# A fused attention and expert kernel: SP's queue in the first slots, routing in parts, and the tile table of the first segment in slot 15

## The chip, the cores and the metric

One Trainium2 chip, one core of it. The metric is the device time of one execution in microseconds; the time of a version is the median of its runs. The profile is of one execution, and its own time stands beside its span below.

## The reference

Input x is [4, 512, 128]. Per batch a modulation vector is made from `silu(c) @ wmod`, and then:

```python
h = _layernorm(x) * (1 + ca) + sa
x = x + ga * attn(h)            # 16 heads of 8, causal softmax, Wo, layer norm
h = _layernorm(x) * (1 + cb) + sb
x = x + gb * moe(h)             # 8 experts of 128 -> 512 -> 128, gelu, top 2 of 8, layer norm
```

The expert part computes `logits = (h @ gate_w + gate_b) / 0.9`, keeps the two largest of the eight, takes the softmax over these two, and adds the two experts' outputs with those weights.

## The kernel before, in words

**Attention.** The 4 batches x 4 groups of four heads are 16 slots, g = 0 to 15 (b = g // 4, q = g % 4; "the second slot" is g = 1, "slot 15" is g = 14). In each, ten steps u = 0 to 9 compute score units on TensorE (line 812, PSUM tile S), which ScalarE exponentiates (line 1162, tile probs) and GpSimd masks (line 527, `select(g, n)`, n = 0 to 4, behind two units each). The value matmuls of slot g - 1 (line 829) are issued in steps 3 and 7 of slot g. The row maxima that the softmax subtracts are made two slots ahead: "fills" (line 794, tile X, three banks in turn) are scores whose row maxima VectorE takes (line 1303, `max_fill`). In step 2 TensorE transposes the 16 maxima of the next slot (line 802, tile M) and in step 3 VectorE's `max_split` (lines 1312 and 1314) writes them to max_out. SP then copies them with two DMAs into two rows of qx (`max_rows`, line 344), and the first score unit of that slot waits for them (line 806).

The PSUM bank M is shared, in program order, by all side work: the turn of x, project_q, project_k and project_v of the next batch (in slots with q = 0), heads and their division (q = 1, lines 839 and 1322 to 1325), the output projection (q = 2, lines 855 and 857), and the logits (q = 3). project_q waits for max_split of the same slot; project_k waits for q_low, project_v for k_low or for `rank_read`.

**SP's queue** is in program order, and so is what it waits for. In slot g it does, in this order: load(g + 3), the q and k rows of a later slot (one kx DMA, four qx DMAs, lines 357 and 360); max_rows(g + 1); for q = 0 the saves of the next batch's projections (line 351); in slot 0 `load_rest` (x of batch 2, four gain and shift broadcasts, four small bias loads, gate_b, Wo, gate_w, a broadcast of b2, x of batch 3); and `clear`, a copy of 516 KB of zeros into a region of x_rows (line 371). `load(4)` waits until the saved rows are in memory. The gains are first used by GpSimd's gate_scale(0) in slot 2, the bias rows by its halves() in slot 3, late_in by line 853 in slot 6, x of batch 2 in slot 3 and x of batch 3 in slot 7.

**Routing.** The logits of batch b are there at the end of slot 4b + 7. In slot 4b + 8 (b = 0 and 1, so in slots 8 and 12) VectorE chooses the experts: `choose_first` in step 0, `choose_second` in step 1, `sum_up` in step 2, each behind the fills of its step; every instruction in them waits for the one before (`then`). TensorE makes the ranks in step 8 (`ranks`), and in step 9 VectorE's `find_places` turns them into row numbers (`rank_read` after line 1412, `slots_set` after line 1417). After batch 1 `make_table(0)` follows at once: eleven small instructions (lines 1422 to 1434) that give each of the 23 tiles of the segment its expert and rows. The table is first read after slot 15's step 7. For batch 2 all of this runs in slot 15, and for batch 3 beside the expert tiles.

**Scatters.** In slots 9 and 13 GpSimd, behind its first mask, puts the batch's rows into x_rows with eight indirect DMAs (`put_rows`, line 602), each for 128 rows and one of the two choices.

**The expert part** runs 46 tiles of 128 rows: SP loads a tile, TensorE turns it and makes the two products, ScalarE the gelu, VectorE the copies and the bias, GpSimd scatters the result; the last batch's attention end is done beside them.

Of the kernel before, what the change touches and what calls it, by code (L numbers as in the profile page):

```python
# [10 lines left out]
ALU = mybir.AluOpType  # L11
# [3 lines left out]
P = 128  # L15
# [10 lines left out]
def build(nc, x, wq, bq, wk, bk, wv, bv, wo, bo, gamma, beta, gate_w, gate_b, w1, b1, w2, b2,  # L26
# [78 lines left out]
    with ExitStack() as ctx:  # L105
# [210 lines left out]
        def _(sp):  # L316
# [56 lines left out]
            def load_rest():  # L373
                load_x(2)
                for dst, src in ((gam_all, gamma), (bet_all, beta), (lng_all, ln_g), (lnb_all, ln_b)):
                    sp.dma_start(dst[:], row(src)).then_inc(bcast_in, 16)

                for t in range(TT):
                    sp.dma_start(bo_raw[:, C * t:C * (t + 1)], bo.rearrange("(o n) -> o n", o=1).to_broadcast([2, C])).then_inc(bias_in, 16)
# [4 lines left out]
                load_x(3)  # L384
# [3 lines left out]
            for g in range(G):  # L388
                b = g // QUADS
                if g >= 1 and g + 3 < G:  # L390
# [4 lines left out]
                if g + 1 < G:  # L395
                    max_rows(g + 1)
                if g % QUADS == 0 and b + 1 < B:
                    save(b + 1)
                if g == 0:
                    load_rest()  # L400
# [50 lines left out]
        def _(pool):  # L451
# [142 lines left out]
            def put_rows(b):  # L594
                s = b // SB
                pool.wait_ge(slots_set, b + 1)
                pool.wait_ge(h2_row, 3 * (b + 1))
                if b % SB == 0:
                    pool.wait_ge(zero_in[s], 16 * (E + 1))
                for k in range(CHOICES):  # L600
                    for t in range(TT):
# [21 lines left out]
            def slot(g):  # L623
                b, q = g // QUADS, g % QUADS
                e = b - 1
                for n in range(NS):
# [28 lines left out]
                    if b >= 2 and q == 1 and n == 0:  # L655
                        put_rows(b - 2)
# [589 lines left out]
        def _(dve):  # L1246
# [121 lines left out]
            def chosen(b, src, n, k):  # L1368
                at = slice(TT * b, TT * (b + 1))
                sel = sels[:, k].rearrange("p e n -> p n e")  # L1370
                then(dve.tensor_tensor(tmp, src, spread(top[:, n, at]), ALU.is_ge))
                then(dve.tensor_tensor(tmp, tmp, order[:].unsqueeze(1).to_broadcast([P, TT, E]), ALU.mult))
                then(dve.tensor_reduce(top[:, n + 1, at], tmp, AX.X, ALU.max))
                then(dve.tensor_tensor(sel, tmp, spread(top[:, n + 1, at]), ALU.is_ge))

            def choose_first(b):
                at = slice(TT * b, TT * (b + 1))
                dve.wait_ge(lg_set, b + 1)
                then(dve.tensor_scalar(lg, logits[:, at, :], 1.0 / TEMP, None, ALU.mult))
                then(dve.tensor_reduce(top[:, 0, at], lg, AX.X, ALU.max))  # L1380
                dve.wait_ge(order_set, E)
                chosen(b, lg, 0, 0)

            def choose_second(b):
                at = slice(TT * b, TT * (b + 1))
                sel1 = sels[:, 0].rearrange("p e n -> p n e")
                then(dve.scalar_tensor_tensor(out=rest, in0=sel1, scalar=LOWEST, in1=lg, op0=ALU.mult, op1=ALU.add))
# [314 lines left out]
```

## Time and profile before

| | |
|---|---|
| runs | 424.46 us median of 3 (422.67 to 426.99) |
| profiled execution | 431.24 us, span 429.5 us |
| busy, share of the span | TensorE 74%, VectorE 61%, GpSimd 49%, ScalarE 47% |
| the sixteen attention slots | from 35.96 us to about 267 us |
| the expert part | to the end |

Read it so: the share of busy time is a mean over two very different parts, and in the attention part the slots differ by the side work that they carry. The rows further down therefore go slot by slot. TensorE's clock has two levels, 2.4 GHz (1.00 in the rows) and 1.2 GHz (0.50).

### The profile page before, as it was taken

What the parts mean: (1) busy time and instruction counts of PE and PEld (TensorE: products, weight loads), DVE (VectorE), ACT (ScalarE), POOL (GpSimd) and SP (SyncE); (2) the same over time, 40 slices, a digit from 0 to 9 for tenths busy, and PEclk for the clock granted to TensorE, in tenths of its full rate; (3) what the DMA queues carried; (4) which work ended last, traced back from release to release, by engine and by line L of the source; (5) the groups of instructions that cost most, each with busy time, mean ns of one, the idle gap of its engine ahead of it and who ended that gap; (6) DMA issues with size and microseconds to landing.
All of it is one profiled execution on the core that took longest, in us unless ns stands there. A gap on an engine that the chain in (4) does not pass through costs nothing.

```text
span 429.5 us, 8259 instructions
## 1 busy us (share of the span) xinstructions
PE 317.6 (74%) x2117; PEld 236.5 (55%) x2117; DVE 261.6 (61%) x1094; ACT 202.9 (47%) x480; POOL 211.2 (49%) x287
## 2 busy tenths in 40 slices
PE   3676894988898877988757663898886698888500
PEld 2344572655564644656425332598876597887500
DVE  6585873786679676777875227266575255665242
ACT  3262453675457744567335632455543243664331
POOL 7455133773327414755356424553676636655422
PEclk9996896999999699998889957899898798988855
DMA  6701187344998627333000001211111233211131
GB/s 142 111 1 52 39 197 244 95 150 118 283 280 261 201 76 235 90 100 100 2 26 27 2 2 50 63 56 45 40 44 43 77 95 98 71 43 46 61 98 49
DMA packets 34727, 40.92 MB, mean 95 GB/s; under 512 B 4955, under 2 KB 25738, under 8 KB 34410
## 3 DMA queue, kind: packets, MB, share of 16 engines
q1 hardware_dynamic: 31970, 34.86, 28.9%
q0 software_dynamic: 2496, 5.13, 3.7%
q10 hardware_dynamic: 216, 0.41, 0.4%
q8 instruction: 18, 0.29, 0.3%
q14 instruction: 27, 0.22, 0.2%
HBM read 27.13 MB, written 21.98 MB: 114 GB/s over the span
## 4 chain that ended last, share of the span: by engine, by line
PE 42%; DVE 22%; issue 11%; POOL 8%; DMA 6%; ACT 5%; SPq 3%; DVEq 1%; POOLq 0%; ACTq 0%
PE X L980 8%; PE S L992 7%; PE O L829 6%; PE S L812 5%; DVE junk L1303 5%; PE X L794 5%; POOL qx L504 2%; PE M L839 2%; DVE stats_e L1256 2%; DMA probs<-x_rows 1%; POOL x_rows L602 1%; ACT probs L1162 1%; DVEq L1561 1%; DMA qx<-max_out 1%; PE M L870 1%
## 5 line engine op out<-in xcount | busy, mean ns | idle before, releaser
L1303 DVE CUSTOM_DVE_ANT_0 junk<-X,mask 128x512 f32<-128x512 f32 (+3 forms) x256 | 113.6, 486 | 53.6 <-PE X L794 53.1
L1162 ACT ACTIVATE probs<-S 128x512 f32<-128x512 f32 x160 | 90.7, 604 | 84.6 <-PE S L812 84.5
L527 POOL TENSOR_SCALAR_AFFINE_SELECT probs<-probs 128x512 f32<-128x512 f32 (+1 forms) x80 | 44.3, 560 | 112.2 <-ACT probs L1162 109.4
L812 PE MATMUL S<-qx,kx 128*128 128x512 f32 (+3 forms) x256 | 82.2, 388 | 14.1 <-DMA qx<-max_out 5.9
L794 PE MATMUL X<-kx,qx 126*128 126x512 f32 (+3 forms) x256 | 76.4, 358 | 9.1 <-DVE maxes L1303 5.5
L1205 ACT ACTIVATE probs<-X,b_cols 128x128 f32<-128x128 f32 x184 | 52.3, 368 | 54.3 <-PE X L980 54.1
L980 PE MATMUL X<-probs 128*128 128x128 f32 x368 | 56.4, 302 | 19.4 <-DVE probs L1564 14.1
L670 POOL DMA_INDIRECT y_rows<-probs,put_to x46 | 45.9, 998 | 43.2 <-DVE probs L1571 36.1
L980 PEld LDWEIGHTS X<-probs 128*128 128x128 f32 x368 | 50.6, 213 | 22.3 <-DVE probs L1564 21.5
L794 PEld LDWEIGHTS X<-kx,qx 126*128 126x128 f32 x256 | 50.6, 208 | 21.8 <-DVE maxes L1303 13.8
L812 PEld LDWEIGHTS S<-qx,kx 128*128 128x128 f32 x256 | 44.1, 201 | 33.5 <-issue 12.1
L992 PE MATMUL S<-w2s,probs 128*128 x368 | 55.5, 299 | 1.5 <-issue 0.9
L992 PEld LDWEIGHTS S<-w2s,probs 128*128 128x128 f32 x368 | 50.4, 212 | 2.9 <-issue 2.6
L829 PE MATMUL O<-probs,v_pad 128*32 128x256 f32 (+3 forms) x512 | 45.6, 480 | 0.0
L602 POOL DMA_INDIRECT x_rows<-h_row,slot_i x32 | 31.1, 973 | 12.8 <-issue 9.3
L1564 DVE COPY probs<-w1s 128x512 f32 x46 | 24.9, 541 | 19.7 <-issue 9.6
L1571 DVE TENSOR_TENSOR probs<-S,w1s 128x128 f32<-128x128 f32 x46 | 13.2, 288 | 23.5 <-PE S L992 23.4
L829 PEld LDWEIGHTS O<-probs,v_pad 128*32 128x32 f32 x512 | 13.8, 117 | 21.3 <-issue 18.4
L1303 DVE DVE_READ_ACCUMULATOR2_ANT maxes<- 128x1 f32 x256 | 20.9, 82 | 0.0
L1557 DVE COPY probs<-O 128x128 f32<-128x128 f32 x23 | 6.5, 284 | 14.3 <-PE O L972 14.3
L504 POOL CAST qx<-probs 32x512 fp32r<-32x512 f32 x16 | 9.7, 606 | 10.7 <-DVE probs L1281 7.8
L1115 ACT ACTIVATE o_spread<-O 128x512 f32<-128x512 f32 x16 | 9.6, 598 | 10.8 <-PE O L829 10.8
(231 smaller groups left out, 399.2 us busy)
## 6 DMA issues: line engine op xcount, KB each, us to landing
x_rows<-x_rows SPq DMA_DIRECT2D x17, 516.0 KB, 4.8
kx<-k_rows SPq DMA_DIRECT2D x12, 256.0 KB, 3.9
qx<-q_rows SPq DMA_DIRECT2D x48, 64.0 KB, 3.1
probs<-x_rows SPq DMA_DIRECT2D x46, 64.5 KB, 1.9
q_rows<-q_out SPq DMA_DIRECT2D x9, 256.0 KB, 3.0
k_rows<-k_out SPq DMA_DIRECT2D x9, 256.0 KB, 3.0
w1s<-in_L_ffn_w SPq DMA_DIRECT2D x2, 1024.0 KB, 8.4
w2s<-in_L_ffn_w SPq DMA_DIRECT2D x4, 512.0 KB, 10.3
```

The lines of the kernel that those rows point to most:

```text
L527: pool.affine_select(out=v, in_=v, compare_op=ALU.is_ge, fill=0.0, base=0, pattern=pattern, channel_multiplier=-1).then_inc(masked, 1)
L602: pool.indirect_dma_start(out=x_rows[s][:, :], out_offset=bass.IndirectOffsetOnAxis(ap=slot_i[:, b, k, t:t + 1], axis=0), in_=h_row[:, k, ...
L670: pool.indirect_dma_start(out=y_rows[:, :], out_offset=bass.IndirectOffsetOnAxis(ap=put_to[:, j:j + 1], axis=0), in_=yt[:, j % YR, :], in_ ...
L794: mm = pe.matmul(X[:, f % 3, col:col + P * (tile + 1)], qx[0:MAX_ROW, r, head, tile * P:(tile + 1) * P], kx[0:MAX_ROW, r, 0:P * (tile + 1) ...
L812: mm = pe.matmul(S[:, (NU * g + u) % 3, col:col + T - P * ch], kx[:, g % RING, ch * P:(ch + 1) * P], qx[:, g % RING, head, ch * P:T], star ...
L829: mm = pe.matmul(O[32 * j:32 * j + 32, ch * P:T], v_pad[:, b % 2, ch, 4 * q + j, :], probs[:, g % 2, at:at + T - P * ch], start=(n == 0), ...
L980: mm = pe.matmul(H1(j)[:, k * P:(k + 1) * P], w1_now[:, j % 2, k * P:(k + 1) * P], x_t[:, j % 2, :], start=True, stop=True, skip_group_che ...
L992: mm = pe.matmul(Y(j), g_t[:, j % 2, k * P:(k + 1) * P], w2s[:, ds(e * (FC * C) + k * C, C)], start=(k == 0), stop=(k == FC - 1))
L1162: act.activation(probs[:, g % 2, u * 512:(u + 1) * 512], S[:, (NU * g + u) % 3], ACT.Exp, scale=SCALE).then_inc(exps, 1)
L1205: act.activation(g_t[:, j % 2, at], H1(j)[:, at], ACT.Gelu, bias=b1_cols[:, ds(e * FC + k)]).then_inc(gelu_set, 1)
L1303: dve.tensor_tensor_reduce(out=junk[:, k % 2, 0:width], in0=X[:, f % 3, col:col + width], in1=mask[:, T - width:T], scale=1.0, scalar=LOWE ...
L1564: dve.tensor_copy(w1_now[:, j % 2, :], w1s[:, ds(at, F)]).then_inc(w1_set, 1)
```

## The change

The order of SP's queue changes in slots 0 to 3: max_rows(2) stands ahead of load(4) in slot 1, and load_rest is split into x of batch 2 (slot 0), the four gain and shift broadcasts (slot 1), the small loads and b2 (slot 2) and x of batch 3 (slot 3). `choose_first` and `choose_second` are cut into six parts, one in each of the steps 0 to 5, and sum_up moves from step 2 to step 6. The last three instructions of find_places become `place_rows`, done in step 0 of the slot after. make_table(0) moves from the end of slot 12 to step 0 of slot 14. put_rows issues two scatters behind each of the first four masks, token tile by token tile, and no longer eight behind the first. The last batches (slot 15 and beside the tiles) do the same instructions at the same places as before.

```diff
@@ -370,34 +370,41 @@
-            def load_rest():
-                load_x(2)
+            def load_gains():
                 for dst, src in ((gam_all, gamma), (bet_all, beta), (lng_all, ln_g), (lnb_all, ln_b)):
                     sp.dma_start(dst[:], row(src)).then_inc(bcast_in, 16)
 
+            def load_late():
                 for t in range(TT):
...
-                load_x(3)
...
+                if g == 1:
+                    max_rows(2)
                 if g >= 1 and g + 3 < G:
...
                     load(g + 3)
-                if g + 1 < G:
+                if g + 1 < G and g != 1:
                     max_rows(g + 1)
...
                 if g == 0:
-                    load_rest()
+                    load_x(2)
+                if g == 1:
+                    load_gains()
+                if g == 2:
+                    load_late()
+                if g == 3:
+                    load_x(3)
@@ -591,14 +598,15 @@
-            def put_rows(b):
+            def put_rows(b, tiles=range(TT)):
...
-                for k in range(CHOICES):
-                    for t in range(TT):
+                for t in tiles:
+                    for k in range(CHOICES):
...
@@ -652,8 +660,8 @@
-                    if b >= 2 and q == 1 and n == 0:
-                        put_rows(b - 2)
+                    if b >= 2 and q == 1 and n < TT:
+                        put_rows(b - 2, (n,))
@@ -1365,29 +1373,37 @@
-            def chosen(b, src, n, k):
+            def chosen(b, src, n, k, half):
...
+                if half == 0:
+                    then(dve.tensor_tensor(tmp, src, spread(top[:, n, at]), ALU.is_ge))
+                    then(dve.tensor_tensor(tmp, tmp, order[:].unsqueeze(1).to_broadcast([P, TT, E]), ALU.mult))
+                else:
+                    then(dve.tensor_reduce(top[:, n + 1, at], tmp, AX.X, ALU.max))
+                    then(dve.tensor_tensor(sel, tmp, spread(top[:, n + 1, at]), ALU.is_ge))
...
+            def choose(b, part):
...
@@ -1412,6 +1428,8 @@
                 dve.sem_inc(rank_read, 1)
+
+            def place_rows(b):
                 then(dve.tensor_tensor(placed[:], sels[:], place[:].unsqueeze(1).to_broadcast([P, CHOICES, E, TT]), ALU.mult))
...
@@ -1451,16 +1469,12 @@
             def route(b, u, bank):
-                if u == 0:
-                    choose_first(b)
-                elif u == 1:
-                    choose_second(b)
-                elif u == 2:
+                if u < 6:
+                    choose(b, u)
+                elif u == 6:
                     sum_up(b)
                 elif u == 9:
                     find_places(b, bank)
-                    if b % SB == SB - 1:
-                        make_table(b // SB)
...
                     if q == 0 and b >= SB:
                         route(b - SB, u, M[:])
+                    if q == 1 and b >= SB and u == 0:
+                        place_rows(b - SB)
+                    if (g, u) == (G - 2, 0):
+                        make_table(0)
```

## Rows read from the trace of the kernel before

**Rows 1.** Busy time by stage: slots 4, 8, 9, 12, 13 (header: the columns).

```profile
core 0: us, PE busy (x) PEld busy (x) DVE busy (x) ACT busy (x) POOL busy (x), PEclk, DMA share, GB/s
...
93.02:106.11 13.09, 11.68 (x83) 7.41 (x82) 9.61 (x42) 8.87 (x17) 5.66 (x28) 1.00 0.47 146
...
145.31:163.02 17.71, 14.13 (x85) 9.15 (x85) 13.73 (x57) 8.06 (x14) 6.28 (x9) 0.87 0.32 96
163.02:176.56 13.54, 11.19 (x89) 7.44 (x87) 9.18 (x41) 6.77 (x12) 8.38 (x10) 1.00 0.61 187
...
200.82:215.24 14.42, 12.20 (x71) 7.57 (x70) 11.83 (x48) 5.71 (x11) 6.29 (x9) 0.76 0.09 32
215.24:233.50 18.26, 12.55 (x87) 7.79 (x86) 13.33 (x63) 6.74 (x13) 11.97 (x15) 0.91 0.10 31
```

**Rows 2.** Timeline of TensorE: start, us, instruction, idle before; starts of slots 1, 2.

```profile
55.09 0.48 PE L812 MATMUL S<-qx,kx 128*128 128x512 f32 x1
...
57.24 1.71 PE L829 MATMUL O<-probs,v_pad 128*32 128x512 f32 x16
...
71.30 0.79 PE L812 MATMUL S<-qx,kx 128*128 128x512 f32 x1 [5.85 <-DMA qx<-max_out]
...
75.02 1.39 PE L829 MATMUL O<-probs,v_pad 128*32 128x512 f32 x12
```

**Rows 3.** Busy time by stage, one microsecond early in slot 2.

```profile
72.00:73.00 1.00, 1.00 (x4) 0.81 (x3) 0.45 (x1) 0.62 (x2) 0.00 (x0) 0.50 0.50 148
```

**Rows 4.** Timeline of VectorE, slot 1: the end of max_split.

```profile
58.60 0.28 DVE L1314 SCALAR_TENSOR_TENSOR max_out<-M,max_out 16x128 fp32r<-16x128 f32 x1
```

**Rows 5.** Timeline of SP's DMA issues, slots 0 to 1.

```profile
56.00 0.59 SPq L320 DMA_DIRECT2D xs<-in_L_attn_x  x1
...
62.47 0.61 SPq L371 DMA_DIRECT2D x_rows<-x_rows  x1
63.22 0.49 SPq L357 DMA_DIRECT2D kx<-k_rows  x1
63.75 2.17 SPq L360 DMA_DIRECT2D qx<-q_rows  x4
65.96 1.20 SPq L344 DMA_DIRECT2D qx<-max_out  x2
```

**Rows 6.** Time to landing: line 371 issued at 62.47; line 360, 67 to 72.

```profile
DMA to landing us min/median/max: 6.6/6.6/6.6
...
DMA to landing us min/median/max: 4.0/4.1/4.1
```

**Rows 7.** TensorE's waits in slot 8: total, times, longest.

```profile
PE M L760 <- DVE max_out L1314: 1.6, 1, 1.6
```

**Rows 8.** TensorE's waits in slot 12.

```profile
PE X L794 <- DVE maxes L1303: 2.2, 3, 1.2
```

**Rows 9.** Timelines of VectorE and GpSimd, slot 12.

```profile
202.98 1.02 DVE L1371 TENSOR_TENSOR pick<-pick,top 128x32 f32<-128x32 f32 x1
...
202.76 2.44 POOL L588 TENSOR_TENSOR h_row<-h_row,h_shift 128x512 f32<-128x512 f32 x2
```

**Rows 10.** Timeline of VectorE, start of slot 13: placing and table.

```profile
216.56 0.23 DVE L1415 TENSOR_TENSOR placed<-sels,place 128x64 f32<-128x64 f32 x1
...
217.21 0.20 DVE L1422 TENSOR_REDUCE n_tiles<-full 1x8 f32<-1x64 f32 x1
...
219.95 0.17 DVE L1434 TENSOR_SCALAR owner_i<-owner 1x23 int32<-1x23 f32 x1
```

**Rows 11.** TensorE's waits in slot 13.

```profile
PE M L802 <- DVE late L1325: 3.8, 1, 3.8
```

**Rows 12.** Timelines of VectorE and TensorE, slot 14.

```profile
235.62 0.28 DVE L1312 TENSOR_SCALAR max_out<-M 16x128 fp32r<-16x128 f32 x1 [1.90 <-PE M L802]
...
237.87 0.49 PE L855 MATMUL M<-bo_two,two_ones 2*128 2x512 f32 x1
...
241.02 0.97 PE L812 MATMUL S<-qx,kx 128*128 128x256 f32 x5
```

**Rows 13.** Timeline of GpSimd, slot 13: the first of eight scatters.

```profile
218.87 1.08 POOL L602 DMA_INDIRECT x_rows<-h_row,slot_i  x1 [0.25 <-issue]
```

More of the change, by code:

```diff
@@ L591, in h2_rows_of @@
                 number_rows(b)
-            def put_rows(b):
+            def put_rows(b, tiles=range(TT)):
                 s = b // SB
[L596 to L599, printed above, removed]
-                for k in range(CHOICES):
-                    for t in range(TT):
+                if 0 in tiles:
+                    pool.wait_ge(slots_set, b + 1)
+                    pool.wait_ge(h2_row, 3 * (b + 1))
+                    if b % SB == 0:
+                        pool.wait_ge(zero_in[s], 16 * (E + 1))
+                for t in tiles:
+                    for k in range(CHOICES):
                         pool.indirect_dma_start(out=x_rows[s][:, :], out_offset=bass.IndirectOffsetOnAxis(ap=slot_i[:, b, k, t:t + 1], axis=0),
@@ L1366, in _ @@
             lg, rest, tmp = (pick[:, n] for n in range(3))
-            def chosen(b, src, n, k):
+            def chosen(b, src, n, k, half):
                 at = slice(TT * b, TT * (b + 1))
                 sel = sels[:, k].rearrange("p e n -> p n e")
[L1371 to L1374, printed above, removed]
@@ L1385, in choose_second @@
+            def choose(b, part):
                 at = slice(TT * b, TT * (b + 1))
                 sel1 = sels[:, 0].rearrange("p e n -> p n e")
-                then(dve.scalar_tensor_tensor(out=rest, in0=sel1, scalar=LOWEST, in1=lg, op0=ALU.mult, op1=ALU.add))
-                then(dve.tensor_reduce(top[:, 2, at], rest, AX.X, ALU.max))
-                dve.tensor_tensor(top[:, 4, at], top[:, 2, at], top[:, 0, at], ALU.subtract).then_inc(below_set, 1)
-                chosen(b, rest, 2, 1)
+                if part == 0:
+                    dve.wait_ge(lg_set, b + 1)
+                    then(dve.tensor_scalar(lg, logits[:, at, :], 1.0 / TEMP, None, ALU.mult))
+                    then(dve.tensor_reduce(top[:, 0, at], lg, AX.X, ALU.max))
+                elif part == 1:
+                    dve.wait_ge(order_set, E)
+                    chosen(b, lg, 0, 0, 0)
+                elif part == 2:
+                    chosen(b, lg, 0, 0, 1)
+                elif part == 3:
+                    then(dve.scalar_tensor_tensor(out=rest, in0=sel1, scalar=LOWEST, in1=lg, op0=ALU.mult, op1=ALU.add))
+                    then(dve.tensor_reduce(top[:, 2, at], rest, AX.X, ALU.max))
+                    dve.tensor_tensor(top[:, 4, at], top[:, 2, at], top[:, 0, at], ALU.subtract).then_inc(below_set, 1)
+                elif part == 4:
+                    chosen(b, rest, 2, 1, 0)
+                else:
+                    chosen(b, rest, 2, 1, 1)
@@ L1541, in _ @@
                             if u == 5:
-                                choose_first(e)
+                                for part in range(3):
+                                    choose(e, part)
                             if u == 6:
-                                choose_second(e)
+                                for part in range(3, 6):
+                                    choose(e, part)
                             if u == 7:
@@ L1636, in side @@
                     add_logits(last, m)
-                    choose_first(last)
+                    for part in range(3):
+                        choose(last, part)
                 elif j == 14:
-                    choose_second(last)
+                    for part in range(3, 6):
+                        choose(last, part)
                 elif j == 15:
@@ L1643, in side @@
                     find_places(last, s)
+                    place_rows(last)
                     make_table(1)
```

9 lines of the change are left out of this document (1 added, 8 removed).

## The prediction

> **What bounds the kernel now.** I read the page first, for the chain that ended last: it runs through TensorE and VectorE lines of the attention part and again through the expert tiles, with DMA, GpSimd and "issue" between them. The change touches only the sixteen attention slots (g = 0 to 15, ten steps u each; "the second slot" is g = 1, "slot 15" is g = 14), so I then took the busy times slot by slot [rows 1]. Slots with the same work can be compared there: 4 and 8 differ by the routing of a batch, 13.09 against 17.71 us; slots 9 and 13 differ mainly in the tile table, 13.54 against 18.26 us. The third view is TensorE's timeline at the start of slot 2: it stands still for 5.85 us until the maxima of slot 2 have landed [rows 2]. The timeline of the other engines shows none of them busy for most of that gap, so whatever shortens it shortens the kernel. After it the granted clock is 0.50, the 1.2 GHz level [rows 3].
>
> **Why the maxima are late.** VectorE has them at 58.60 + 0.28 = 58.88 us [rows 4]. SP issues them only at 65.96 [rows 5], 7.1 us later, because in its queue load_rest (from 56.00 on), the first spare clear (62.47) and load(4) (63.22 to 65.92) stand in front [rows 5]. They have landed just before TensorE resumes at 71.30, some 4.7 us after the second issue began, with the fresh clear and load(4) ahead of them.
>
> **Part 1, SP's queue.** After the change SP does, from 56.00: x of batch 2 (0.59 us), clear(0, 0) (0.61), and is at 57.3 waiting for the maxima. They are issued at 58.9 to 60.1 (1.20 us for both halves, [rows 5]). In front of them in the DMA queue lie the last saves, x and the clear. The slowest transfer of this stretch, that clear, took 6.6 us to land [rows 6]; from a start near 56.6 this is 63.2. TensorE would be ready at 71.30 - 5.85 = 65.45. So the maxima are in time by about 2 us and the 5.85 us go.
> What was behind the gap then shows. Slot 2's first fill (line 794) needs load(4). It is now issued behind the maxima: from 60.1, one kx issue of 0.49 and four qx issues of together 2.17 [rows 5], the last one started near 62.3. With the 4.1 us to landing that the same loads took in the next slot [rows 6] it is there at 66.4, and the fill wants it at about 65.9: I take 0.5 us off. The low end is nothing lost, the high end is the 6.6 us of the clear: 68.9, 3.0 us late.
> The clock: from slot 1's start to its first value matmul TensorE needs 57.24 - 55.09 = 2.15 us, in slot 2 the same instructions take 75.02 - 71.30 = 3.72 us at half clock [rows 2, 3]. Without the idle stretch the 1.57 us go too. Sum of part 1: 5.85 + 1.57 - 0.5 = 6.9 us.
> Moved loads: load_gains (four broadcasts) is wanted by GpSimd's gate_scale(0) in slot 2. It is issued by about 65, lands by about 69 with 4.1 us, and gate_scale may wait one or two microseconds. Behind it on GpSimd are the masks of slot 2, which TensorE wants only in slot 3, steps 3 and 7; they cover it, and without them the same wait would be the price. load_late (eight small transfers and the b2 broadcast) goes behind the maxima of slot 3, is wanted by halves() in the middle of slot 3 and by line 853 in slot 6; x of batch 3 is wanted in slot 7. load(5) and load(6) are each pushed back by at most the few issues of load_gains or load_late, and are wanted a slot or more after their issue. All at 0; the bound above is the 6.6 us landing once more, but a slot (13.09 us in slot 4, [rows 1]) or most of one lies in front of each.
>
> **Part 2, routing over the steps of slots 8 and 12.** No instruction is removed. What changes is that at most four of them stand between two fills, instead of six and seven. In slot 8 the burst holds back max_split, and TensorE waits 1.6 us for it at project_q [rows 7]. After the change only parts 0 to 2 stand ahead of max_split, so about half the burst is still in front and TensorE has its own steps 0 to 4 to do meanwhile: the 1.6 us go. Parts 3 to 5 and sum_up fall into the chain of q_low and k_low; VectorE idles for 17.71 - 13.73 = 4.0 us in this slot [rows 1], most of it there, and that hides them up to about 0.1. I take 1.5. Bounds: 0, if these parts only move the delay, and 17.71 - 13.09 = 4.6, if slot 8 becomes slot 4 [rows 1].
> In slot 12 no projection is made; TensorE waits 2.2 us in three pieces for row maxima [rows 8]. VectorE is the bound there (11.83 busy of 14.42 us, [rows 1]). One routing line, 1371, took 1.02 us there, where line 1415 takes 0.23 for twice the elements [rows 10]; it lies inside GpSimd's two h_shift additions of together 2.44 us (line 588) and ends when the first of them must end [rows 9]. After the change one more fill stands in front of this line, so part of that time does useful work. I take 1.8 of the 2.2 us; bounds 0 and 2.2.
> The Trainium skill (SBUF — State Buffer, "SBUF: two separate sides") says that the port pair shared by VectorE and GpSimd is an exclusive lock for an instruction with two SBUF inputs. By that, the row agrees, and the rule speaks against spreading the parts over a slot, where each may meet another GpSimd instruction; it is the third case below.
>
> **Part 3, places and table.** In slot 12, step 9, find_places and make_table stand on VectorE in front of fills 0 and 1 of slot 13. Line 1415 starts at 216.56, the table's first line at 217.21, its last at 219.95 and takes 0.17 [rows 10]: 0.65 us of placing, 2.9 us of table, eleven instructions. TensorE waits 3.8 us for the division behind them [rows 11]. The table moves out, the placing stays in front of fill 1: 2.8 us gained (bounds 2.2, with the placing wholly exposed, and 18.26 - 13.54 = 4.7). The mean clock of slot 13 is 0.91 [rows 1], which is 3.3 us at the lower level; by the ratio above (1.57 lost in 3.72) this costs 1.4 us, of which I give 1.0 to this wait. Together 3.8 us.
> In slot 14 there are no fills. VectorE is idle for 1.90 us ahead of max_split at 235.62 [rows 12]. The table now takes 2.9 us from the slot's start, so max_split ends 0.9 us later, at 237.1. Queued behind it: the maxima of slot 15, issued from 237.1 to 238.3 and wanted after slot 14's last scores, which start at 241.02, and the wait of TensorE's end_project, reached at 237.87 [rows 12]. The first is covered by 2.7 us, the second by 0.7. Cost 0; if that cover were gone, 0.9.
>
> **Part 4, scatters two per mask.** The eight scatters of a batch start at 218.87 in slot 13, and at 1.08 us and 0.25 of issue each [rows 13] they hold back GpSimd's second mask by some 10.6 us. These masks are used one slot later and TensorE does not wait for them. 0 both ways. The order of the two choices is swapped, which nothing waits for singly.
>
> **Sum.** 6.9 + 1.5 + 1.8 + 3.8 = 14.0 us. The profiled execution took 431.24 us (span 429.5), so 417.2. Against the median of 424.46 us the same share (0.9675) is 410.7 us. Nothing in the expert part waits for an absolute time, so all of it moves forward.
>
> **The cases.** *As summed* (0.62): 410.7.
> *The loads of slot 4 become the wait* (0.15): load(4) lands at 68.9. Then TensorE gains about 3.0 us at the start of slot 2 and the clock stays low: 10.1 in all, 414.5. For it: everything on SP's queue shares it, and DMA was near full in this stretch. Against it: far fewer bytes are ahead. The Trainium skill (DMA: Bandwidth & Descriptors, "Queues, rings and completion order") has each engine take a ring's descriptors in their order; by that the maxima also wait for the clear in front of them, and that they were only there at 71.30, behind the clear and load(4), agrees.
> *The parts meet GpSimd* (0.17): each piece of routing with two inputs waits for a mask or h_shift, and the chain of the projections takes up the parts. Slots 8 and 12 then give nothing, and slot 13 keeps its low clock: 14.0 - 3.3 - 1.0 = 9.7, which is 414.9. For it: line 1371. Against it: the h_shift additions end at 205.2 [rows 9], before part 2, and masks leave GpSimd idle between them.
> *Both of these, with the table's 0.9 us exposed in slot 14 and the placing's 0.6 in slot 13* (0.04): 14.0 - 3.9 - 4.3 - 1.5 = 4.3, which is 420.2, about 1% and hardly to be told from before.
> *Slower* (0.02): load(4) is issued only when slot 1's maxima are done. From a landing at 65.9 + 14.0 us = 79.9 the gain is gone, at 84.2 the kernel is 1% slower. No transfer here took over 6.6 us.
> A measurement of this kernel can tell about 1% from no change, 4.2 us. The first three cases lie beyond it: faster 0.94, same 0.04, slower 0.02. Low end: all upper bounds, 7.4 + 4.6 + 2.2 + 4.7 = 18.9, 405.6. High end: 3.0 + 0 + 0 + 2.8 = 5.8, 418.7.
>
> **What would show it.** Right: TensorE's idle at the start of slot 2 below 1 us, released by qx from q_rows if by anything, and a full clock there; slot 2 about 1.6 us shorter, slot 8 near 16.2, slot 12 near 12.6, slot 13 near 14.5; no division wait over 1 us in slot 13; max_split of slot 15 near 3.6 us into slot 14. Wrong: a wait for k_rows or q_rows loads of 3 us in slot 2, a GpSimd wait for the gains that reaches TensorE, several VectorE instructions of over 0.5 us among the parts, or a new wait of end_project in slot 14.

## The result and the profile after

| | before | after |
|---|---|---|
| runs | 424.03 us median of 4 (422.67 to 426.99) | 408.79 us median of 4 (407.37 to 410.67) |
| profiled execution | 431.24 us, span 429.5 | 410.67 us, span 408.9 |

The changed kernel is faster: ratio 0.9589, 95% interval 0.9548 to 0.9630. On a second chip the same pair gave 0.9627 (0.9559 to 0.9694). Medians are of all executions of a kernel, while ratios leave out the few that were more than 1.5% longer than the fastest of the same kernel, so the two need not agree to the last digit.

Slots are named by g from here on: slot 14 is g = 14, the fifteenth, which the title counts as slot 15.

Busy time by stage of the kernel after, slots 1, 2, 8, 9, 12, 13 and 14 (stretch, length, busy time of each engine, then granted clock, DMA share, GB/s); slots 8, 9, 12 and 13 answer to [rows 1]:

```profile
53.62:63.85 10.23, 10.18 (x84) 7.48 (x83) 7.43 (x32) 6.30 (x13) 3.93 (x7) 1.00 0.71 220
63.85:74.33 10.48, 10.43 (x82) 7.29 (x82) 8.74 (x39) 6.68 (x15) 7.14 (x9) 1.00 0.37 125
...
135.90:150.79 14.89, 12.19 (x85) 7.67 (x85) 12.39 (x54) 7.85 (x15) 7.00 (x10) 1.00 0.36 112
150.79:164.35 13.56, 11.20 (x89) 7.44 (x87) 9.77 (x44) 6.77 (x12) 9.23 (x11) 1.00 0.58 173
188.80:201.90 13.10, 10.84 (x70) 6.93 (x70) 11.51 (x49) 6.39 (x11) 6.18 (x9) 0.89 0.09 29
201.90:216.58 14.68, 12.52 (x87) 8.37 (x86) 10.83 (x52) 6.33 (x12) 10.07 (x13) 0.88 0.09 29
216.58:224.68 8.10, 7.24 (x61) 4.27 (x60) 5.40 (x24) 4.81 (x9) 4.27 (x7) 1.00 0.06 19
```

In slots 1 and 2 TensorE is now busy for all but 0.05 us each, at full clock. The starts of the slots (the first score matmul of each, line 812 before) give the length of every slot in every profiled run of this study. This table is the yardstick for all that follows. Where a kernel leaves them alone, slots 5, 6, 9 and 14 repeat to 0.1 us. Slot 1 of the old queue takes 15.94 to 16.38 us. Slots 7, 8, 12 and 13, in which the clock falls in most profiles, spread more: with the old routing at the lower clock slot 8 took 17.70 to 18.08 us (mean clock 0.85 to 0.87), and slot 13, with the table ahead of it, 18.08 to 19.60.

| us | before | after | after, 2nd | queue | max first | spread | table | parts | placing | burst | warm | h2 earlier | divide first | table later |
|---|---|---|---|---|---|---|---|---|---|---|---|---|---|---|
| slot 1 | 16.21 | 10.23 | 10.20 | 10.20 | 13.85 | 10.24 | 16.38 | 15.94 | 16.12 | 10.19 | 17.35 | 10.20 | 10.21 | 10.24 |
| slot 2 | 11.80 | 10.48 | 10.49 | 10.47 | 13.29 | 10.50 | 11.69 | 11.79 | 11.89 | 10.49 | 10.34 | 10.47 | 10.46 | 10.48 |
| slot 5 | 13.54 | 13.55 | 13.54 | 13.54 | 13.54 | 13.56 | 13.54 | 13.54 | 13.54 | 13.55 | 13.56 | 13.55 | 10.94 | 10.94 |
| slot 6 | 11.31 | 11.31 | 11.36 | 11.36 | 11.36 | 11.31 | 11.36 | 11.31 | 11.36 | 11.32 | 11.31 | 11.36 | 12.77 | 13.14 |
| slot 7 | 14.35 | 13.55 | 14.37 | 14.34 | 14.36 | 14.36 | 13.54 | 14.35 | 14.36 | 14.69 | 14.70 | 14.34 | 15.13 | 15.03 |
| slot 8 | 17.71 | 14.89 | 16.09 | 18.08 | 18.08 | 18.08 | 21.54 | 15.96 | 17.70 | 16.45 | 18.07 | 16.08 | 16.20 | 14.77 |
| slot 9 | 13.54 | 13.56 | 13.55 | 13.55 | 13.54 | 13.56 | 13.54 | 13.55 | 13.55 | 13.55 | 13.56 | 13.55 | 11.25 | 11.26 |
| slot 12 | 14.41 | 13.10 | 13.00 | 14.28 | 14.28 | 14.64 | 14.27 | 13.00 | 14.28 | 12.19 | 14.40 | 11.86 | 11.86 | 11.87 |
| slot 13 | 18.26 | 14.68 | 14.54 | 18.21 | 18.37 | 19.60 | 14.08 | 18.08 | 18.38 | 14.11 | 18.50 | 14.69 | 11.87 | 12.56 |
| slot 14 | 8.10 | 8.11 | 8.09 | 8.11 | 8.11 | 8.11 | 9.65 | 8.09 | 8.11 | 9.52 | 8.10 | 8.11 | 9.60 | 8.11 |
| from slot 15 | 187.9 | 184.3 | 180.8 | 180.9 | 180.9 | 182.1 | 180.2 | 180.5 | 184.6 | 180.2 | 181.6 | 181.2 | 181.2 | 180.9 |

Before against after: slot 1 5.98 us shorter, slot 2 1.32, slot 8 2.82, slot 12 1.31, slot 13 3.58, together 15.0 us. The two profiled executions differ by 20.6 us. Of the other 5.6, 3.6 lie from slot 15 on, a stretch that took 187.9 us in this one profile and 180.2 to 184.6 in all others, whichever the kernel; 0.8 lie in slot 7, whose mean clock was 0.92 before and 1.00 after. They vary from profile to profile, and the medians, 15.2 us apart, do not show them. Slot 3, which the queue's edits also reach, takes 9.89 to 9.98 us with load_rest whole in slot 0 and 9.97 to 10.13 with it spread.

Timelines of the kernel after. TensorE at the start of slot 2 (against [rows 2]) and SP's issues in slots 0 and 1 (against [rows 5]):

```profile
63.85 0.40 PE L820 MATMUL S<-qx,kx 128*128 128x512 f32 x1
...
66.13 1.71 PE L837 MATMUL O<-probs,v_pad 128*32 128x512 f32 x16
...
55.17 0.61 SPq L371 DMA_DIRECT2D x_rows<-x_rows  x1
57.43 1.19 SPq L344 DMA_DIRECT2D qx<-max_out  x2
58.75 0.50 SPq L357 DMA_DIRECT2D kx<-k_rows  x1
59.30 1.82 SPq L360 DMA_DIRECT2D qx<-q_rows  x4
61.16 0.43 SPq L375 DMA_DIRECT2D gam_all<-in_L_attn_gamma  x1
```

The maxima are issued 6.4 us ahead of their use, and no idle time is printed at 63.85. The stretch to the first value matmul takes 2.28 us where it took 3.72. The landing times of the clear issued at 55.17 and of the four q_rows loads issued at 59.30 (against [rows 6]):

```profile
DMA to landing us min/median/max: 5.0/5.0/5.0
...
DMA to landing us min/median/max: 2.2/2.3/2.5
```

TensorE's waits in slots 8, 12 and 13 of the kernel after (against [rows 7], [rows 8] and [rows 11]; total, times, longest):

```profile
PE M L768 <- DVE max_out L1322: 0.7, 1, 0.7
...
PE X L802 <- DVE maxes L1311: 1.7, 2, 1.0
...
PE M L810 <- DVE late L1333: 0.6, 1, 0.6
```

The division's 3.8 us are 0.6 now; the wait for row maxima in slot 12 has only fallen from 2.2 to 1.7.

### The profile page after: what moved, and what is told of

Same layout as the page of the kernel before. It is cut to its first block, busy times and chain, and to the rows that moved or that the text cites. A ratio compares the mean times of both kernels' runs of the same rounds, so it can differ in the third digit from the quotient of the medians.

```text
span 408.9 us, 8257 instructions
## 1 busy us (share of the span) xinstructions
PE 307.0 (75%) x2117; PEld 228.9 (56%) x2117; DVE 263.0 (64%) x1094; ACT 202.7 (50%) x480; POOL 211.0 (52%) x287
## 4 chain that ended last, share of the span: by engine, by line
PE 43%; DVE 24%; issue 12%; POOL 6%; ACT 5%; DMA 5%; DVEq 2%; SPq 1%; POOLq 0%; ACTq 0%
PE X L988 7%; PE S L1000 7%; PE O L837 6%; DVE junk L1311 6%; PE S L820 5%; PE X L802 4%; PE M L847 2%; DVE stats_e L1264 2%; DMA probs<-x_rows 1%; DVEq L1582 1%; POOL x_rows L610 1%; DVE probs L1585 1%; ACT probs L1170 1%; DVE maxes L1311 1%; DMA y_rows<-probs,put_to 1%
## 5 line engine op out<-in xcount | busy, mean ns | idle before, releaser
L820 PE MATMUL S<-qx,kx 128*128 128x512 f32 (+3 forms) x256 | 79.8, 378 | 8.2 <-ACT probs L1170 5.0
L802 PE MATMUL X<-kx,qx 126*128 126x512 f32 (+3 forms) x256 | 73.5, 346 | 8.3 <-DVE maxes L1311 4.7
L988 PE MATMUL X<-probs 128*128 128x128 f32 x368 | 55.3, 298 | 19.2 <-DVE probs L1585 13.8
L988 PEld LDWEIGHTS X<-probs 128*128 128x128 f32 x368 | 49.5, 209 | 21.9 <-DVE probs L1585 21.1
L802 PEld LDWEIGHTS X<-kx,qx 126*128 126x128 f32 x256 | 49.1, 202 | 20.6 <-DVE maxes L1311 13.2
L820 PEld LDWEIGHTS S<-qx,kx 128*128 128x128 f32 x256 | 43.0, 197 | 26.6 <-issue 11.5
L1000 PE MATMUL S<-w2s,probs 128*128 x368 | 53.2, 291 | 1.5 <-issue 1.1
L1000 PEld LDWEIGHTS S<-w2s,probs 128*128 128x128 f32 x368 | 48.1, 204 | 2.9 <-issue 2.5
L837 PE MATMUL O<-probs,v_pad 128*32 128x256 f32 (+3 forms) x512 | 44.4, 469 | 0.0
L837 PEld LDWEIGHTS O<-probs,v_pad 128*32 128x32 f32 x512 | 13.5, 114 | 19.7 <-issue 16.7
```

Of the source, the lines that this page charges most:

```text
L802: mm = pe.matmul(X[:, f % 3, col:col + P * (tile + 1)], qx[0:MAX_ROW, r, head, tile * P:(tile + 1) * P], kx[0:MAX_ROW, r, 0:P * (tile + 1) ...
L820: mm = pe.matmul(S[:, (NU * g + u) % 3, col:col + T - P * ch], kx[:, g % RING, ch * P:(ch + 1) * P], qx[:, g % RING, head, ch * P:T], star ...
L837: mm = pe.matmul(O[32 * j:32 * j + 32, ch * P:T], v_pad[:, b % 2, ch, 4 * q + j, :], probs[:, g % 2, at:at + T - P * ch], start=(n == 0), ...
L988: mm = pe.matmul(H1(j)[:, k * P:(k + 1) * P], w1_now[:, j % 2, k * P:(k + 1) * P], x_t[:, j % 2, :], start=True, stop=True, skip_group_che ...
L1000: mm = pe.matmul(Y(j), g_t[:, j % 2, k * P:(k + 1) * P], w2s[:, ds(e * (FC * C) + k * C, C)], start=(k == 0), stop=(k == FC - 1))
```

## The experiments

The labels of the table's columns are given with each.

### Slots 1 and 2: order or number

**The queue alone** ("queue"): all edits of `block.sync` of the change, nothing else.

> The kernel before with the changes to SP's queue alone (slots 0 to 3), routing, table and scatters as before. Theory (the prediction's part 1): the 5.85 us of TensorE's idle time ahead of slot 2 go, its first 3.7 us run at full clock, together 6.9 to 7.4 us off the kernel before, so about 1.7% faster; slots 8, 12 and 13 stay at 17.7, 14.4 and 18.3 us. Rival (the loads of slot 4 become the wait): TensorE idles about 3 us in slot 2 for q_rows loads, gain 3 us, 0.7%.

Measured: 418.77 us against 425.36, ratio 0.9832 (0.9778 to 0.9886). Slots 1 and 2 take 10.20 and 10.47 us, together 7.34 us less than before, close to the theory's upper value. No wait for the loads of slot 4 appears.

**Only the maxima first** ("max first"), load_rest whole in slot 0:

```diff
+                if g == 1:
+                    max_rows(2)
...
-                if g + 1 < G:
+                if g + 1 < G and g != 1:
                     max_rows(g + 1)
```

> The kernel before with only max_rows(2) moved ahead of load(4) in slot 1; all of load_rest stays in slot 0. Theory (SP's issue queue is what makes the maxima late): SP reaches them at about 63.1 instead of 65.96, so the wait ahead of slot 2 shrinks by 2.2 to 3.5 us to about 3 us and the clock still falls for part of it; gain 2.5 to 4 us, less than half of that of the whole queue change. Rival (the DMA queue's backlog, above all the clear, sets the landing, not the issue): the maxima land near 69 whatever the order, gain 2 us or less. Second rival (the order alone is enough): as much as the whole queue change, 7 us.

Measured: ratio 0.9969 (0.9907 to 1.0032). SP's issue of the maxima and TensorE's timeline at the start of slot 2 of this kernel (its slot 1 starts at 54.30):

```profile
62.34 1.22 SPq L344 DMA_DIRECT2D qx<-max_out  x2
...
68.15 0.80 PE L814 MATMUL S<-qx,kx 128*128 128x512 f32 x1 [3.48 <-DMA qx<-max_out]
69.67 0.79 PE L796 MATMUL X<-kx,qx 126*128 126x512 f32 x1 [0.73 <-DMA qx<-q_rows]
```

The wait for the maxima shrinks by 2.4 us, but the next thing is late: the q_rows loads now stand behind them, and with the slow clock slot 2 is 1.49 us longer. Slots 1 and 2 together gain 0.87 us, where the theory expected 2.5 to 4. The number lies within the first rival's (2 us or less), but not its reason: the maxima were issued earlier and did land earlier.

Two things had made them late, and the traces give the size of each. Counted from the start of slot 1, SP issues the maxima at 10.9 us in the kernel before, at 8.0 in this one and at 3.8 in the changed kernel. From the second of the two issues to the landing (in the first two kernels, to TensorE's start) it takes 4.7, 5.2 and 2.5 us. So of the earlier landing in the changed kernel 7.1 us are the earlier issue and 2.2 us the quicker landing.

**Only the spreading** ("spread"), the maxima still behind load(4). The diff is against the kernel with all edits of the queue:

```diff
-                if g == 1:
-                    max_rows(2)
...
-                if g + 1 < G and g != 1:
+                if g + 1 < G:
                     max_rows(g + 1)
```

> The kernel before with load_rest spread over slots 0 to 3 but the maxima of slot 2 still behind load(4). Theory (both the number of issues ahead and the bytes ahead count): SP gets to load(4) at once when the saves have landed, near 59, has it issued at about 62 and the maxima at 62 to 63, landing near 65 to 66: a wait of 1 to 2 us at most ahead of slot 2, the clock stays high, gain 5 to 7 us, most of that of the whole queue change. Rival (the order is what matters): a wait of over 4 us remains.

Measured: ratio 0.9821 (0.9751 to 0.9892), slots 1 and 2 at 10.24 and 10.50 us. SP and TensorE in this kernel:

```profile
57.75 1.82 SPq L360 DMA_DIRECT2D qx<-q_rows  x4
59.62 1.20 SPq L344 DMA_DIRECT2D qx<-max_out  x2
...
63.54 0.39 PE L817 MATMUL S<-qx,kx 128*128 128x512 f32 x1
```

The maxima are issued 2.2 us later than in the changed kernel and are still in time; no wait is left. So the spreading carries the whole 7.3 us, and the order that gives the change its first words carries nothing beside it. The expected wait of 1 to 2 us did not come either.

**The clock's share** ("warm"): the kernel before with work for TensorE in the gap.

```diff
+                    if (g, u) == (2, 0):
+                        pe.wait_ge(grow_set, 2)
+                        for _ in range(24):
+                            pe.matmul(M[:, 0:P], ident[:], ident[:], start=True, stop=True)
```

> The kernel before with 24 matmuls without use (ident by ident into M) in the gap ahead of slot 2, so that TensorE is not idle while the maxima are on their way. Theory (of the 7.3 us of slots 1 and 2, 1.3 to 1.6 are the clock alone): slot 1 stays at 16.2 us, slot 2 falls from 11.8 to about 10.4 us with its granted clock at 1.00. Rival (slot 2 is longer for another reason, such as load_rest's transfers): slot 2 stays at 11.8.

One execution, 425.52 us. Slots 1 and 2 of this kernel (busy time by stage):

```profile
54.91:72.26 17.35, 15.71 (x133) 12.79 (x131) 8.18 (x35) 7.28 (x14) 5.05 (x8) 1.00 0.81 246
72.26:82.59 10.33, 10.28 (x81) 7.52 (x82) 7.60 (x33) 5.81 (x12) 6.35 (x7) 1.00 0.17 58
```

Slot 2 falls from 11.80 to 10.33 us although the maxima are as late as ever: 1.5 us of its length was the 1.2 GHz level that followed the idle time. Slot 1 is 1.1 us longer than in the kernel before. TensorE was not what held it, since the dummy work had ended 1.59 us before the maxima landed. Counted from slot 1's start SP issued them 0.3 us later (11.2 against 10.9), and the rest is a slower landing.

### Slots 8 and 12: the parts

**The parts alone** ("parts"): `choose` in steps 0 to 5 and sum_up in step 6, in the kernel before.

```diff
             def route(b, u, bank):
-                if u == 0:
-                    choose_first(b)
-                elif u == 1:
-                    choose_second(b)
-                elif u == 2:
+                if u < 6:
+                    choose(b, u)
+                elif u == 6:
                     sum_up(b)
```

> The kernel before with only the choice of experts cut into six parts over steps 0 to 5 and sum_up in step 6; placing and table stay where they were. Theory: slot 8 is 1.5 to 2.8 us shorter and slot 12 1.3 to 1.8 us; gain 3 to 4.5 us, 0.7 to 1.0%. Rival (the gain of slot 8 in the changed kernel came from the clock, which fell in slots 7 and 8 by the phase of the run and not by the routing): slot 8 gains 1.5 us or less wherever its granted clock is as low as before. Rival (parts meet GpSimd): no gain.

Measured: 420.68 us against 425.36, ratio 0.9911 (0.9858 to 0.9965). Slots 8 and 12 of this kernel, and slot 8 of the changed kernel's second profile:

```profile
145.18:161.14 15.96, 13.94 (x85) 9.14 (x85) 13.02 (x57) 8.06 (x14) 6.27 (x9) 0.86 0.35 107
198.92:211.92 13.00, 11.17 (x71) 6.86 (x70) 11.89 (x49) 5.96 (x12) 6.30 (x9) 0.84 0.10 31
...
138.66:154.75 16.09, 14.05 (x85) 9.15 (x85) 12.24 (x54) 8.07 (x14) 6.27 (x9) 0.85 0.30 93
```

Slot 8 is 15.96 us at clock 0.86, where before it was 17.71 at 0.87: 1.75 us by the routing. Over all profiles in which the clock fell at the start of slot 8, it is 15.96 to 16.45 with the parts and 17.70 to 18.08 without, so the routing is worth 1.3 to 2.1 us there. Slot 12 loses 1.41 us.

**The changed kernel again** ("after, 2nd"), unedited.

> The changed kernel once more, on the same chip as the next two, as their base and to see what a second profile does. Theory (slot 8 gained 1.75 us by the routing and about 1.1 by a granted clock that happened to be high): slots 1, 2, 9, 10, 13 and 14 repeat within 0.1 us, slot 8 reads 14.9 at full clock or about 16 where the clock is low in it. Rival (slot 8 gains 2.8 us by the routing itself): 14.9 at any clock.

Measured: 409.62 us against 427.30, ratio 0.9627. Slot 8 is 16.09 us at clock 0.85, not 14.89 at 1.00. That settles the rival of the run before it: of the 2.8 us by which slot 8 is shorter in the first pair of profiles, about 1.1 are a clock that was high in the first profile. A third profile agrees, slot 8 of the last version below:

```profile
137.58:152.34 14.76, 12.16 (x85) 7.66 (x85) 12.28 (x54) 7.85 (x15) 5.29 (x9) 1.00 0.36 112
```

Slots 9, 12 and 14 repeat within 0.1 us; slot 13 misses that by little (14.54 against 14.68).

**h2_rows_of one mask earlier** ("h2 earlier"), in the changed kernel:

```diff
-                        if q == 3 and n == 4 and not soon:
+                        if q == 3 and n == 3 and not soon:
                             h2_rows_of(e)
```

> The changed kernel with GpSimd's h2_rows_of one mask earlier (behind the fourth mask of slots 7 and 11 instead of the fifth), so that its additions are over before the choice of experts begins. Theory (GpSimd's additions hold back the two-input and two-port instructions of VectorE): the first parts in slots 8 and 12 lose their long instructions (0.4 to 1.1 us become 0.2), slots 8 and 12 are 0.5 to 1.2 us shorter together. Rival (VectorE is not the bound there once the parts are spread, or the later masks cost as much): no change, below 0.2%.

Measured: ratio to the kernel before 0.9571 (0.9515 to 0.9626), where the changed kernel has 0.9589 and 0.9627: the runs can't tell them apart, the slots can. VectorE's first parts in slot 12 of the changed kernel, then of this one:

```profile
190.65 1.09 DVE L1392 TENSOR_SCALAR pick<-logits 128x32 f32<-128x32 f32 x1
...
192.61 0.41 DVE L1380 TENSOR_TENSOR pick<-pick,top 128x32 f32<-128x32 f32 x1
193.06 0.45 DVE L1381 TENSOR_TENSOR pick<-pick,order 128x32 f32<-128x32 f32 x1
```

```profile
191.77 0.64 DVE L1392 TENSOR_SCALAR pick<-logits 128x32 f32<-128x32 f32 x1
...
193.28 0.22 DVE L1380 TENSOR_TENSOR pick<-pick,top 128x32 f32<-128x32 f32 x1
193.53 0.33 DVE L1381 TENSOR_TENSOR pick<-pick,order 128x32 f32<-128x32 f32 x1
```

The same instructions are shorter when GpSimd's additions end earlier, and slot 12 falls from 13.0 or 13.1 to 11.86 us. The three lines differ by 0.76 us in sum. The clock is not the rest of the 1.2 us: the version "divide first" below has the same edit and, at a mean clock of 0.86, the same slot 12 as this kernel at 1.00:

```profile
189.55:201.41 11.86, 10.44 (x70) 6.78 (x70) 10.74 (x49) 5.79 (x12) 4.63 (x8) 0.86 0.11 35
```

What does make up the rest was not isolated. In slot 8 (16.08 against 16.09) the edit brings nothing. The same three instructions took 0.50, 0.19 and 0.27 us there in the changed kernel's second profile and 0.18, 0.22 and 0.19 in this one, so there was little to shorten. So the theory holds in slot 12 and the rival's "no change" in slot 8.

### Slots 13 and 14: table, placing, scatters

**The table alone** ("table"), moved to slot 14 in the kernel before:

```diff
                     find_places(b, bank)
-                    if b % SB == SB - 1:
-                        make_table(b // SB)
...
                         route(b - SB, u, M[:])
+                    if (g, u) == (G - 2, 0):
+                        make_table(0)
```

> The kernel before with only the tile table moved from the end of slot 12 to the start of slot 14. Theory: TensorE's wait of 3.8 us for the first division in slot 13 falls to about 1 us, slot 13 is 2.8 to 3.8 us shorter, slot 14 is unchanged at 8.1 us although the table stands in front of max_split; gain about 3.5 us, 0.8%. Rival (the table turns into a new wait in slot 14): slot 14 is 0.9 us or more longer and the gain is 2 to 2.6 us.

Measured: ratio 0.9966 (0.9919 to 1.0013). Slots 8, 13 and 14 of this kernel, and TensorE's wait in slot 14:

```profile
146.73:168.27 21.54, 16.73 (x85) 10.30 (x85) 14.46 (x57) 7.97 (x15) 7.00 (x10) 0.76 0.31 96
220.33:234.42 14.09, 11.11 (x88) 7.36 (x86) 10.79 (x50) 6.70 (x12) 9.32 (x12) 1.00 0.11 35
234.42:244.06 9.64, 7.31 (x61) 4.28 (x60) 7.05 (x24) 4.81 (x9) 4.92 (x8) 1.00 0.03 9
...
PE M L855 <- DVE max_out L1314: 1.5, 1, 1.5
```

Slot 13 loses 4.2 us, more than forecast, but slot 14 is 1.55 us longer. That was the rival, which had named 0.9 us or more: the two slots together are 2.6 us shorter, and the theory's 0.8% of the whole kernel does not show. The timelines of VectorE and GpSimd in this kernel show why:

```profile
234.79 2.00 DVE L1423 TENSOR_TENSOR_SCAN tile_end<-goes_on,n_tiles 1x8 f32<-1x8 f32 x1
236.82 0.72 DVE L1424 TENSOR_TENSOR passed<-tile_no,tile_end 1x184 f32<-1x184 f32 x1
...
234.31 1.28 POOL L564 TENSOR_TENSOR xs<-xs,bias_mid 128x512 f32<-128x512 f32 x1
235.54 2.74 POOL L527 TENSOR_SCALAR_AFFINE_SELECT probs<-probs 128x512 f32<-128x512 f32 x5
```

A scan over eight elements of one partition takes 2.00 us beside an addition and masks; in the changed kernel it takes 0.16. That the burst of eight scatters had pushed these out of slot 13 is tested in the next run. By the Trainium skill (SBUF — State Buffer, "SBUF: two separate sides") a VectorE instruction with two inputs in SBUF blocks while a GpSimd instruction that reads SBUF holds the port pair that they share. The trace agrees, and here the wait outlasts one instruction: the scan spans the end of the addition (235.59) and of the first mask, and ends at 236.79, 0.03 us behind the second mask.

**The burst again** ("burst"), in the changed kernel:

```diff
-                    if b >= 2 and q == 1 and n < TT:
-                        put_rows(b - 2, (n,))
+                    if b >= 2 and q == 1 and n == 0:
+                        put_rows(b - 2)
```

> The changed kernel with the eight scatters of slots 9 and 13 again in one burst behind the first mask. Prediction (part 4 costs and brings nothing): slots 13, 14 and 15 as in the changed kernel, no change. Rival, from the run with the table alone, whose scan in line 1423 took 2.00 us beside GpSimd's late masks and addition: the burst pushes these into slot 14, the table meets them there, slot 14 is about 1.5 us longer with a wait of end_project, 0.4% slower than the changed kernel.

Measured: 412.78 us against 426.40, ratio 0.9639 (0.9582 to 0.9697), which alone would not tell it from the changed kernel. Slot 14 does: 9.52 us against 8.11 and 8.09. VectorE and TensorE in it:

```profile
221.45 1.88 DVE L1441 TENSOR_TENSOR_SCAN tile_end<-goes_on,n_tiles 1x8 f32<-1x8 f32 x1
...
226.85 0.50 PE L863 MATMUL M<-bo_two,two_ones 2*128 2x512 f32 x1 [1.34 <-DVE max_out L1322]
```

The spread scatters bring nothing in slot 9 (13.55 us either way). Slot 13 took 14.11 us here at full clock and 14.54 to 14.69 with them spread at 0.88 to 0.90; whether the clock is all of that difference is not shown. But the spread scatters keep GpSimd's late masks out of slot 14, and that is worth 1.4 us once the table is there.

**The placing alone** ("placing"), in the kernel before:

```diff
                 dve.sem_inc(rank_read, 1)
+            def place_rows(b):
...
+                    if q == 1 and b >= SB and u == 0:
+                        place_rows(b - SB)
```

> The kernel before with only the placing (lines 1415 to 1417) moved behind the first fill of slots 9 and 13; the tile table stays in front of the fills of slot 13. Theory: slot 9 unchanged at 13.54 us, the scatters start no later; slot 13 at 18.3 us or up to 0.6 us shorter, since the table is still ahead of the division. Rival (placing is what holds slot 13): over 1 us shorter.

One execution, 429.80 us. Slot 9 is 13.55, slot 13 is 18.38 us, and TensorE's wait for the division is unchanged at 3.8 us. As expected of the theory, placing by itself is worth nothing while the table is ahead of the division.

### Two versions that beat both

**Divisions ahead of the fills** ("divide first"): slots 5, 9 and 13 had the same 13.54 us in every kernel so far, with waits for the division. In addition to h2_rows_of earlier:

```diff
                 for u in range(NU):
+                    if e >= 0 and q == 1 and u in (1, 4, 6, 8):
+                        divide(e, (1, 4, 6, 8).index(u), M[:])
                     for n, f in fills_of(g, u):
                         max_fill(n, f)
...
-                        if q == 1 and u in (1, 4, 6, 8):
-                            divide(e, (1, 4, 6, 8).index(u), M[:])
```

> A version meant to beat both: the changed kernel with h2_rows_of one mask earlier (as in the run before) and with VectorE's divisions in slots 5, 9 and 13 ahead of the fills of their step instead of behind them. Theory (these slots hang on the chain heads, division, next use of bank M, in which TensorE waits 0.8, 0.8 and 0.5 us): slots 5, 9 and 13 fall from 13.55, 13.55 and 14.7 to 12 to 13 us each, together with slot 12 a gain of 3 to 5 us on the changed kernel, 1%. Rival (the fills behind the division are late instead, and TensorE waits for row maxima): the three slots stay within 0.3 us.

Measured: 405.56 us, on the same chip as 409.62 for the changed kernel, so 4.1 us faster; ratio to the kernel before 0.9531 (0.9461 to 0.9602). Slots 5, 9 and 13 and what comes behind the last of them:

```profile
98.99:109.92 10.93, 10.52 (x88) 7.49 (x87) 8.90 (x40) 6.38 (x12) 3.96 (x6) 1.00 0.91 297
...
154.03:165.28 11.25, 10.74 (x89) 7.43 (x87) 9.39 (x44) 6.53 (x12) 7.24 (x9) 1.00 0.66 199
201.41:213.28 11.87, 10.72 (x87) 7.42 (x86) 10.45 (x52) 6.29 (x12) 8.32 (x10) 1.00 0.09 25
213.28:222.88 9.60, 7.31 (x61) 4.28 (x60) 7.01 (x26) 5.06 (x10) 5.97 (x9) 1.00 0.10 30
```

They gain 2.6, 2.3 and 2.7 us, more than the theory's waits added up. Part is given back: slot 6 is 1.4 us longer, where TensorE waits 1.3 us for the maxima (DMA share 0.91 in slot 5), and slot 7 0.8 us at a lower clock. Slot 14 is at 9.60 us again: slot 13 is now so short that the scatters and late masks reach into it.

**The table behind max_split** ("table later"):

```diff
-                    if (g, u) == (G - 2, 0):
+                    if (g, u) == (G - 2, 3):
                         make_table(0)
```

> The version before this one with the tile table of slot 14 moved from step 0 to step 3, behind max_split. Theory (in step 0 the table stands in front of max_split and meets GpSimd's scatters and late masks there; lines 1441, 1442, 1450 and 1451 took 0.68, 0.80, 0.71 and 0.68 us instead of 0.16 to 0.34): slot 14 falls from 9.6 to 8.1 us, TensorE's wait of 1.4 us in front of line 863 goes, slots 0 to 13 as before; 0.3% faster than that version. Rival (the table then holds back the statistics of step 5): slot 14 is 8.1 us but slot 15 longer by as much.

Measured: 402.32 us against 426.83, ratio 0.9436 (0.9392 to 0.9481). Slot 14 is back at 8.11 us, 1.5 us less, and the statistics of step 5 are not held up to any effect: from slot 15 on it takes 180.9 us, against 181.2. The diff is against the version before this one, whose ratio was 0.9531 (0.9461 to 0.9602) on another chip; the intervals overlap, so the runs do not show how much the times gained, and the slot does. In the same two profiles slot 8 is 1.4 us shorter and slot 13 0.7 longer, with the clock at 1.00 against 0.84 and at 0.86 against 1.00. In the first three instructions of the table nothing blocks any more (a later one, line 1447, still takes 0.75 us beside a mask):

```profile
214.93 0.20 DVE L1440 TENSOR_REDUCE n_tiles<-full 1x8 f32<-1x64 f32 x1
215.16 0.16 DVE L1441 TENSOR_TENSOR_SCAN tile_end<-goes_on,n_tiles 1x8 f32<-1x8 f32 x1
215.35 0.34 DVE L1442 TENSOR_TENSOR passed<-tile_no,tile_end 1x184 f32<-1x184 f32 x1
```

By the ratios, 0.9436 against 0.9627 and 0.9589, it is between 1.6 and 2.0% faster than the changed kernel.

## Why the prediction was right, and where it was not

- **Part 1, 6.9 us forecast, 7.3 measured** (slots 1 and 2, in the changed kernel and with the queue alone). The idle time and the clock came as summed; the clock's share was put at 1.57 us, and the run with dummy work shows 1.5. The 0.5 us for load(4) was mis-sized: its loads landed in 2.2 to 2.5 us, not 4.1, and nothing waited. GpSimd did wait 1.9 us for the gains, hidden as said.
- **The cause given for the late maxima was too wide.** This is the step of part 1 that did not hold. It named load_rest, the clear and load(4) as standing in front, and made load(4)'s place part of the gain. The run with spreading alone shows that this place is worth nothing; the run with the order alone gains 0.9 us. What mattered was load_rest ahead of all of them: without it the maxima were issued 7.1 us earlier and landed 2.2 us quicker. How much of the second is bytes and how much the number of transfers was not separated.
- **Part 2, slot 8: 1.5 forecast, 1.75 measured at the same clock.** The other 1.1 us of the first pair of profiles came with a clock that was high in slots 7 and 8 of the profile after, which is luck and no merit of the sum; no step foresaw that the slot's length depends on it so much.
- **Part 2, slot 12: 1.8 forecast, 1.3 to 1.4 measured.** The term was mis-sized because GpSimd kept its hold on the parts: the first of them took 1.09 us. This is the third case of the prediction, true in slot 12 and small; that a further 1.2 us could be had there was found by moving h2_rows_of.
- **Part 3, slot 13: 3.8 forecast, 3.6 measured.** Its make-up differs. The wait for the division fell by 3.2 us, more than the 2.8; the 1.0 us of clock did not come, as slot 13's mean clock is 0.88 after and was 0.91 before. In the two profiles with the divisions at their old place in which slot 13 ran at full clock, with the table alone and with the burst, it took 14.08 and 14.11 us, some 0.5 less. The first of these has the placing where it was and the second has it moved, so moving the placing brings nothing that can be seen there either.
- **Part 3, slot 14: cost 0 forecast, 0 measured**, but its reason was incomplete. The table's 2.9 us were taken as given, and GpSimd beside them makes them longer. In the changed kernel they are 3.6 us, max_split ends 4.2 us into the slot and not near 3.6, and TensorE comes to end_project (line 863) 0.16 us behind it, where 0.7 were forecast:

```profile
220.50 0.28 DVE L1322 SCALAR_TENSOR_TENSOR max_out<-M,max_out 16x128 fp32r<-16x128 f32 x1
...
220.94 0.50 PE L863 MATMUL M<-bo_two,two_ones 2*128 2x512 f32 x1
```

In the kernel with the table alone they are 5.2 us (234.55 to 239.75), and the cover is gone. The zero was near to failing.
- **Part 4 is the step that failed.** It put the scatters at "0 both ways", since TensorE waits for none of the masks behind them. It asked who waits for the masks and not what else runs beside them once they are late. In the changed kernel the spread scatters are worth 1.4 us in slot 14.
- **The sum.** 14.0 us forecast; 15.0 in the slots of the first pair of profiles, or about 13.9 without the clock of slot 8, and 14.1 with the changed kernel's second profile. That the sum is so close is in part luck: parts 1 and 2 gave 0.4 and 0.25 us more than forecast, slot 12 gave 0.4 to 0.5 less, and in slot 13 a larger wait stood in for a clock that did not rise. The high end of the range took 2.8 us for part 3, whose own lower bound was 2.2. The measured ratio on the second chip, 0.9627 with an interval from 0.9559 to 0.9694, holds the 0.9675 forecast; the first, 0.9589 (to 0.9630), lies a little below it, and what makes up that rest was not isolated.

## What to carry to other kernels

In this kernel a small transfer that TensorE waited for was late by what the queue issued and moved ahead of it, and taking away what wasn't needed yet did what changing the order did not. When chains of short VectorE instructions are moved, look at what GpSimd does at their new place: beside its 128-partition work an instruction of 0.16 us can take 2 us. And judge each part by the stage that it touches, since a part worth under 1% may not show in the times at all.

## What the runs showed of the hardware

Where the granted clock falls changes from run to run, and what a wait costs depends on it. In most profiles the clock fell in the last 2 to 5 us of slot 7, which took 14.3 us or more, and slot 8 began at the lower level. In three TensorE entered slot 8 at full clock: the kernel with only the table moved and the first profile after, where slot 7 took 13.5 us, and the last version, where the low stretch lay earlier in slot 7. With the parts spread slot 8 then takes 14.89 and 14.77 us. With the choice of experts still in one burst it takes 21.54: TensorE gets to project_q sooner, stands longer, and then runs at half clock. TensorE's timeline in that kernel (only the table moved):

```profile
155.67 2.07 PE L760 MATMUL M<-hT,wqs 128*128 128x512 f32 x2 [3.11 <-DVE max_out L1314]
156.75 1.52 PE L812 MATMUL S<-qx,kx 128*128 128x128 f32 x2
```

So the burst's price was 1.75 us where the clock was low anyway, and 6.6 us in this pair (21.54 against 14.89). Only one profile shows the burst at full clock.

A VectorE instruction on a single partition and eight elements took 2.00 and 1.88 us for 0.16 beside GpSimd's wide ones, longer than the 1.0 to 1.2 us of the 128x32 ones held up in slot 12. Its own size does not bound the wait, which here went on over more than one GpSimd instruction.
